# Row panels stored as dense 2 MB half panels, with partition 32q + r at place 4r + q

## The edit

The rows in HBM were [panel, partition, 8,192 columns]: a row load took 128 runs of 16 KB, each 32 KB behind the last. They become [panel, half, 32, 4, 4,096]: half a panel is 2 MB without gaps, and place 4r + q in it holds the row of partition 32q + r. The load reads the source as q, r, columns (4 x 32 x 4,096, with q steps of 16 KB and r steps of 64 KB), into the same 128 partitions. The host writes the array in that order. Compute and waits are as before.

```diff
--- before.py
+++ after.py
@@ -43,6 +43,7 @@
 
 CHUNKS = 2
 CHUNK = N // CHUNKS
+QUADS = 4
 
 
 LAST_WIDTHS = (CHUNK, CHUNK // 2, CHUNK // 4, 3 * CHUNK // 16, CHUNK // 16)
@@ -85,7 +86,7 @@
 def build_program():
     nc = bass.Bass("TRN2", target_bir_lowering=False)
 
-    rows = nc.dram_tensor("rows", [FAR, P, N], F32, kind="ExternalInput").ap()
+    rows = nc.dram_tensor("rows", [FAR, CHUNKS, P // QUADS, QUADS, CHUNK], F32, kind="ExternalInput").ap()
     own_colx = nc.dram_tensor("own_colx", [OWN_LOADS, P, OWN // OWN_LOADS, COLX], F32, kind="ExternalInput").ap()
     far_colx = nc.dram_tensor("far_colx", [FAR // TOGETHER, P, TOGETHER * COLX], F32, kind="ExternalInput").ap()
     tail_xt = nc.dram_tensor("tail_xt", [P, TAIL, HALVES, P], F32, kind="ExternalInput").ap()
@@ -220,7 +221,8 @@
                     if n >= SLOTS:
                         sp.wait_ge(act_summed, n - SLOTS + 1)
                         sp.wait_ge(dve_summed, n - SLOTS + 1)
-                    sp.dma_start(row_ring[:, n % SLOTS, 0:columns.stop - columns.start], rows[j, :, half * CHUNK + columns.start:half * CHUNK + columns.stop])\
+                    sp.dma_start(row_ring[:, n % SLOTS, 0:columns.stop - columns.start],
+                                 rows[j, half, :, :, columns].rearrange("r q n -> q r n"))\
                         .then_inc(rows_in[n % SLOTS], 16)
             for g, (first, last) in enumerate(BATCHES):
                 sp.wait_ge(act_normalised, sum(len(panels) for panels in ACT_NORMS[:g + 1]))
@@ -515,7 +517,8 @@
         columns = adj[core * OWN_ROWS:(core + 1) * OWN_ROWS].reshape(OWN_ROWS, N // P, P).transpose(1, 2, 0)
         colx = np.concatenate([columns, x_panels], axis=2)
         in_maps.append({
-            "rows": np.ascontiguousarray(far_rows),
+            "rows": np.ascontiguousarray(
+                far_rows.reshape(FAR, QUADS, P // QUADS, CHUNKS, CHUNK).transpose(0, 3, 2, 1, 4)),
             "own_colx": np.ascontiguousarray(
                 colx[own].reshape(OWN_LOADS, OWN // OWN_LOADS, P, COLX).transpose(0, 2, 1, 3)),
             "far_colx": np.concatenate(
```

## The program it belongs to

```python
deg = adj.sum(axis=1)                    # adj: 8192 x 8192, float32
dis = (deg + 1e-8) ** (-0.5)
a_norm = dis[:, None] * adj * dis[None, :]
h = a_norm @ x                           # x: 8192 x 256
y = x + h @ W.T + b                      # W: 256 x 256
out = (y - y.mean(-1)) / sqrt(y.var(-1) + 1e-5)
```

## Baseline

| what | value |
|---|---|
| time, median of 2 runs | 833.73 us (833.31 to 834.14) |
| the profiled execution's own time | 830.89 us |
| its span, slowest core (core 5) | 829.3 us |
| spans of the eight cores | 827.3 to 829.3 us |
| busy: PE / DVE / ACT / POOL | 364.2 / 280.8 / 256.5 / 193.7 us |
| moved by DMA | 278.35 MB, mean 336 GB/s |

### Profiler output for the unedited kernel

The page is one execution under the profiler, slowest core; times in us unless marked ns, Lnnn a source line. Parts: engine busy times, 40 slices in busy tenths (PEclk is TensorE's granted clock), DMA queues, the critical chain, the costliest instruction groups (busy, mean ns, idle before and its releaser), DMA issues.

```text
span 829.3 us, 3054 instructions; the slowest of 8 cores (827.3 to 829.3 us)
## 1 busy us (share of the span) xinstructions
PE 364.2 (44%) x614; PEld 156.9 (19%) x614; DVE 280.8 (34%) x196; ACT 256.5 (31%) x307; POOL 193.7 (23%) x137
## 2 busy tenths in 40 slices
PE   0206252442534342634335534335252435269786
PEld 0102121111211111211111211112121112134355
DVE  0333342333332324323323333243243242343444
ACT  0122342333332323323323333243243232353344
POOL 0893211221211212111212112122112121340001
PEclk9856677576765777666767665857667577769977
DMA  8999999999999999999999999999999999999993
GB/s 257 338 341 339 343 335 348 342 345 339 343 340 341 348 345 341 341 341 342 341 349 340 349 347 342 337 345 346 342 346 346 345 343 345 343 345 344 345 342 134
DMA packets 19750, 278.35 MB, mean 336 GB/s; under 512 B 2193, under 2 KB 2322, under 8 KB 3346
## 3 DMA queue, kind: packets, MB, share of 16 engines
q1 hardware_dynamic: 17424, 241.18, 85.0%
q10 hardware_dynamic: 2306, 36.96, 13.1%
HBM read 277.09 MB, written 1.05 MB: 335 GB/s over the span
## 4 chain that ended last, share of the span: by engine, by line
DMA 90%; DVE 8%; issue 1%; PE 0%; ACT 0%; SPq 0%; DVEq 0%; POOLq 0%; POOL 0%; ACTq 0%
DMA row_ring<-rows 90%; DVE sums L369 8%; PE ps L493 0%; DVE stats L405 0%; SPq L217 0%; ACT row_ring L309 0%; POOLq L97 0%; DVEq L368 0%; POOL dis L252 0%; ACT squares L341 0%; ACT res L346 0%; SPq L222 0%; SPq L223 0%; DVE mean_var L407 0%; DVE tail_y L400 0%
## 5 line engine op out<-in xcount | busy, mean ns | idle before, releaser
L443 PE MATMUL ps<-col_ring 128*128 128x512 f32 x424 | 305.0, 886 | 426.7 <-ACT col_ring L319 426.7
L369 DVE TENSOR_REDUCE sums<-row_ring 128x1 f32<-128x2048 f32 (+2 forms) x115 | 256.4, 2230 | 500.5 <-DMA row_ring<-rows 500.3
L309 ACT ACTIVATE row_ring<-row_ring 128x2048 f32<-128x2048 f32 (+2 forms) x115 | 214.7, 1867 | 524.1 <-DMA row_ring<-rows 523.9
L443 PEld LDWEIGHTS ps<-col_ring 128*128 128x128 f32 x424 | 118.7, 294 | 611.6 <-issue 611.6
L252 POOL TENSOR_TENSOR dis<-deg,minus_half 128x1 f32<-128x1 f32 x56 | 32.7, 584 | 600.4 <-DVE deg L375 600.4
L248 POOL TENSOR_TENSOR col_sum<-col_sum,col_ring 128x1024 f32<-128x1024 f32 x56 | 131.0, 2339 | 1.0
L443 PE MATMUL ps<-own 128*128 128x512 f32 x64 | 27.6, 592 | 0.0
L319 ACT ACTIVATE col_ring<-col_ring,dis 128x256 f32<-128x256 f32 x53 | 26.2, 495 | 1.0 <-POOL dis L252 1.0
L309 ACT ACTIVATION_READ_ACCUMULATOR row_ring<-row_ring 128x1 f32 x115 | 21.6, 188 | 0.0
L453 PE MATMUL ps<-wt_sb,xt_sb 128*128 128x256 f32 x12 | 4.8, 586 | 29.7 <-DVE wt_sb L358 29.7
L443 PEld LDWEIGHTS ps<-own 128*128 128x128 f32 x64 | 12.2, 190 | 15.3 <-issue 15.3
(11 more groups left out here) (41 smaller groups left out, 48.3 us busy)
## 6 DMA issues: line engine op xcount, KB each, us to landing
row_ring<-rows SPq DMA_DIRECT2D x111, 2048.0 KB, 24.4
col_ring<-far_colx ACTq DMA_DIRECT2D x13, 2560.0 KB, 18.9
own<-own_colx SPq DMA_DIRECT2D x2, 2560.0 KB, 18.0
col_ring<-far_colx ACTq DMA_DIRECT2D x1, 2176.0 KB, 17.5
row_ring<-rows SPq DMA_DIRECT2D x1, 1024.0 KB, 18.9
out<-res SPq DMA_DIRECT2D x4, 256.0 KB, 2.5
row_ring<-rows SPq DMA_DIRECT2D x1, 512.0 KB, 13.8
xt_sb<-tail_xt ACTq DMA_DIRECT2D x1, 384.0 KB
```

The lines of the kernel that those rows point to most:

```text
L309: act.activation(part, part, ACT.Copy, accum_out=sums[:, j, 1 + 2 * c:2 + 2 * c])\
L369: dve.tensor_reduce(sums[:, j, 2 + 2 * c:3 + 2 * c], row_ring[:, n % SLOTS, width // 2:width], AX_X, ALU.add).then_inc(dve_summed, 1)
L443: ins = pe.matmul(h_ps(h, i), x[:, h * P:(h + 1) * P], columns[:, i * BANK:(i + 1) * BANK], start=first, stop=last)
```

## Forecast, written ahead of the run

The prediction took row loads as the bound, on four engines: 61.4 MB per engine (58.7 MB of rows plus a sixteenth of 43.5 MB) at 26.5 GB/s, 2,320 us, plus 17 of tail and launch, some 2,330 us; range 2,150 to 2,630.

## On the chip

Run time went up by 186.7%.

The kernel after takes 2,385.88 us (median of 11 runs, 2,381.62 to 2,396.59) against 832.23 us of before (10 runs): a ratio of 2.8667, 95% interval 2.8624 to 2.8711. In the profiled execution all eight cores are alike, 2,373.9 to 2,382.3 us.

The account below looks back on a forecast made before the run.

Parts of the forecast that it names:

- four of the sixteen DMA engines: Row loads: dealt along the source's outermost dimension, now 4 quads, so each runs on four engines; slower by over 2%, chance 0.80.
- What bounds the kernel: Whole kernel: row loads set the end, 90% of the chain of waits, with DVE and ACT working only a third of the time.
- Packets stay as many: Row loads: the change removes nothing; the same bytes move in the same 16 KB runs, with an unchanged packet count.
- The rate of one engine: Row loads: each of four engines moves 26.5 GB/s, estimated a tenth above the fastest rate of before, 23.75 GB/s.
- The other transfers: Column, own and small transfers: each engine carries a sixteenth of 43.5 MB besides its 58.7 MB of rows, at 26.5 GB/s.
- The other side: Row loads: still dealt to all sixteen engines, 342 GB/s whatever the addresses, 834 us; chance of within 2% 0.14.

## Afterwards

### Why the prediction was right, and where it was wrong

The prediction said 2,330 us, 2,150 to 2,630; the kernel took 2,386 us.

**Main cause.** A row load whose source pattern has 4 outermost runs on four of the sixteen DMA engines, as the prediction expected. The row loads set the end before and after, so the time grows from 832.23 to 2,385.88 us with what four engines take. With the addresses of before (but for a gap behind every 32 partitions) and only the outermost dimension made 4, the kernel takes 2,391.94 us, and with the changed layout read in four loads of 32 partitions, which keep all sixteen engines busy, it takes 1,245.36 us. With 8 outermost the rate is twice as high, 216 GB/s at half the engines' time in place of 107 at a quarter. And each of the 115 row loads has 12 small packets fewer with four outermost, 8 fewer with eight, and as many as before with sixteen.

The Trainium skill, "DMA: Bandwidth & Descriptors", section "Why a DMA increments its semaphore by 16 and not by 1", has a transfer dealt to the largest count up to 16 that divides the outermost sizes of both sides. The runs agree at 4, 8 and 16: DMA shares of 0.25, 0.50 and 1.01.

**What bounds the kernel: right.** The prediction took the row loads as the bound, with DVE and ACT waiting. In the kernel after, DVE is busy 12% of the span and ACT 11%, and a row load still ends their waits (2,042.8 us of ACT's idle time).

**"Packets stay as many": wrong.** They fell from 19,750 to 18,370. The data runs are as many, but 1,380 small packets are gone, 12 per row load. No term of the sum rests on the count, so the forecast didn't suffer; and it is the plainest sign of the number of engines that a load runs on.

**The rate of one engine: right within 2%, in part by luck.** It was estimated at 26.5 GB/s, "a tenth more" than the 23.75 of the fastest stretch of before. A half panel of 2,097,152 bytes every 19.49 us on four engines is 26.9 GB/s each. But a tenth over 23.75 is 26.1, no row of before shows a stretch with only some of the engines busy, and the fastest one, from 826 to 828 us, moved the stores of the output and not row loads (a line of the view of `out` in before):

```profile
L229 SPq DMA_DIRECT2D out<-res x4: 343/352/430, 824.9 to 826.4; - x4
```

The Trainium skill, "DMA: Bandwidth & Descriptors", section "Where 436 GB/s comes from", has 435 GB/s for sixteen, which gives an estimate of 27.2 for one; the trace stays 1% under it.

**The other transfers: the term that was mis-sized.** The prediction put 2.7 MB per engine of column, own and small transfers at the same 26.5 GB/s, 103 us. They took some 180 us: the twelve later column loads make the half panels beside them 119 us later in all, 9.9 us each, and the first three half panels come 63 us late behind the loads of the start. The time adds up as 112 x 19.49 = 2,183 us of rows, 119, 63, and 17 of tail and smaller delays, 2,382 us of span. A column load runs on all sixteen engines, and with all of them busy one engine moves less: 289 GB/s over sixteen is 18.1 GB/s each, from 1,143 to 1,148 us, against 26.9 before and behind it. So these bytes should have been priced near the shared rate of before, 342/16 or 21.4 GB/s, and the rows beside them too. What else delays the start wasn't taken apart. The two misses partly cancel: the rows took 33 us less than the 2,216 us that 26.5 GB/s gives, the rest some 79 us more.

**The other side, "all sixteen engines, 342 GB/s whatever the addresses, 834 us": both halves fell.** The load isn't dealt to sixteen engines. And read with sixteen engines, the changed layout gives 223 GB/s and 1,245.36 us. The two limits don't add. Four engines ask for 107 GB/s, which these addresses give, so the change pays for the engines alone: with four engines, 2,386 us with the new addresses and 2,392 us with the old ones are the same within the spread of the runs. Only when all sixteen engines work does the order of the places set the rate. It is the order and not the density: dense half panels with neighbouring partitions 16 KB apart keep 343 GB/s and 834.74 us, and partitions in sixteen runs, 512 KB between neighbours in the old rows of 32 KB, fall to 223 GB/s and 1,236.75 us.

The Trainium skill, "DMA: Bandwidth & Descriptors", section "Latency and other measured facts", has 207 GB/s for copies between HBM tensors whose partitions lie 512 KiB apart, and 214 GB/s as the full rate with a padded distance. So by it 512 KiB costs little; here the row loads fall from 342 to 223 GB/s at that distance, and the measurement decides. It offers contiguous tiles as a cure. The dense half panels in order, at 343 GB/s, agree; the dense half panels with 64 KB or 256 KB between neighbours give 223 and 225 GB/s, so a block without gaps isn't enough.

### What to carry to other kernels

Look at the outermost dimension on both sides of a transfer before anything else about it: a rearrange that puts 4 ahead of 32 left a bandwidth-bound kernel four engines of sixteen and cost a factor of 2.87. The page shows it without a timeline, in the DMA share and in small packets per load. When that is mended by splitting the load, look at the rate again with the share at 1.00: a share says that engines are busy, not that they are fed. An order that puts neighbouring partitions 64 KB or more apart still cost about half of before's time again here (ratios of 1.49 to 1.50).

### What was not expected of the hardware

Sixteen busy engines moved 223 to 225 GB/s on the slowest core, from 300 to 400 us, for three unlike orders, with neighbours 64, 256 and 512 KB apart (219 to 236 over all cores); 16 and 32 KB gave 343 and 342. No run here shows where between 32 and 64 KB it turns, whether the distance does it or the interleaving of the runs, or why.

The ceiling is not one of the addresses alone. Cores 2 and 3 in the kernel that reads the changed layout in four loads of 32 partitions, each from 300 to 400 and from 740 to 1,000 us:

```profile
300.00:400.00 100.00, 28.52 (x41) 10.94 (x40) 23.65 (x15) 22.02 (x25) 14.27 (x10) 0.64 1.01 236
740.00:1000.00 260.00, 137.96 (x240) 56.90 (x240) 94.11 (x60) 91.08 (x107) 54.30 (x38) 0.74 1.01 359
```
```profile
300.00:400.00 100.00, 28.97 (x40) 11.30 (x40) 22.96 (x15) 21.32 (x25) 13.70 (x10) 0.64 1.01 225
740.00:1000.00 260.00, 71.54 (x96) 27.62 (x96) 57.20 (x38) 52.85 (x60) 37.09 (x26) 0.61 1.01 228
```

Both start near 230 GB/s. Core 2 then goes to 359 GB/s in the same layout and ends at 1,035.6 us, core 3 stays at 228 and ends at 1,235.6. It isn't one kernel's oddity: with the old rows of 32 KB and sixteen runs, core 4 goes from 223 to 359 GB/s in the same two stretches and ends at 1,045.7 us. In before the cores end within 2 us of each other. What set core 2 free wasn't tried; that it ran ahead of the other cores, and no longer read with them in step, is a guess.
